# Two gated layers with a sparse expert stage: keys zeroed by ScalarE, a second one-hot table, quarter loads in another order, six rows of a token in one run

**Profile.** The page is one execution under the profiler, slowest core; times in us unless marked ns, Lnnn a source line. Parts: engine busy times, 40 slices in busy tenths (PEclk is TensorE's granted clock), DMA queues, the critical chain, the costliest instruction groups (busy, mean ns, idle before and its releaser), DMA issues.

```text
span 599.6 us, 9300 instructions
## 1 busy us (share of the span) xinstructions
PE 507.7 (85%) x2296; PEld 360.3 (60%) x2296; DVE 375.7 (63%) x1061; ACT 196.1 (33%) x417; POOL 223.2 (37%) x200
## 2 busy tenths in 40 slices
PE   5999748999999789999889772989999999999700
PEld 1544327878888367778777351657776667667500
DVE  6699995555665887878689760334454544444348
ACT  0200025443343345466435020323444333333300
POOL 4377930100000000013331721657777754434434
PEclk9799959999999999999899787989999999999955
DMA  7321022043331000001170339995666544444396
GB/s 236 99 52 26 2 52 71 27 130 119 122 96 54 0 2 0 0 1 63 37 192 10 106 92 285 280 264 170 176 172 173 179 156 127 134 138 128 126 295 200
DMA packets 63666, 68.84 MB, mean 115 GB/s; under 512 B 6445, under 2 KB 56221, under 8 KB 63493
## 3 DMA queue, kind: packets, MB, share of 16 engines
q1 hardware_dynamic: 55461, 47.88, 28.3%
q0 software_dynamic: 6096, 17.44, 9.2%
q10 hardware_dynamic: 2064, 3.01, 1.4%
HBM read 55.67 MB, written 12.64 MB: 114 GB/s over the span
## 4 chain that ended last, share of the span: by engine, by line
PE 58%; DVE 20%; issue 10%; DMA 6%; POOL 3%; ACT 2%; DVEq 1%; POOLq 0%; SPq 0%; ACTq 0%
PE psum L1404 14%; PE psum L1647 12%; PE psum L1666 9%; PE psum L1424 5%; PE psum L1571 4%; PE psum L1561 4%; DMA xh<-token_rows,V_words 3%; DVE mem L865 3%; DVE X L1334 3%; DVE nt L826 2%; PE psum L1656 2%; PE psum L1584 2%; POOL pair_rows L523 1%; PE psum L1344 1%; DMA mem<-pair_rows 1%
## 5 line engine op out<-in xcount | busy, mean ns | idle before, releaser
L1647 PE MATMUL psum<-mem 128*128 x316 | 114.0, 485 | 5.6 <-DVE mem L1095 5.4
L523 POOL DMA_INDIRECT pair_rows<-mem,V_words x79 | 79.8, 1010 | 90.7 <-ACT mem L779 78.9
L1666 PE MATMUL psum<-mem,V_words 88*128 88x256 f32 x316 | 84.3, 390 | 15.8 <-issue 12.6
L503 POOL TENSOR_TENSOR w_lo<-w_raw,w_hi 128x512 fp32r<-128x512 f32 (+1 forms) x13 | 13.9, 1089 | 183.6 <-ACT w_hi L620 158.1
L1647 PEld LDWEIGHTS psum<-mem 128*128 128x128 f32 x316 | 59.6, 198 | 36.2 <-issue 16.6
L1666 PEld LDWEIGHTS psum<-mem,V_words 88*128 88x128 f32 x316 | 54.9, 194 | 22.1 <-issue 13.6
L779 ACT ACTIVATE mem<-psum,weight 128x256 f32<-128x256 f32 x79 | 37.4, 473 | 77.8 <-PE psum L1666 77.8
L517 POOL DMA_INDIRECT xh<-token_rows,V_words x48 | 52.2, 1087 | 24.7 <-issue 12.9
L1095 DVE COPY mem<-x_all 128x256 f32 x79 | 25.1, 318 | 56.3 <-PE psum L1647 43.3
L1404 PE MATMUL psum<-xT_hi,w_hi 128*128 128x512 f32 x120 | 48.7, 405 | 4.4 <-DVE mem L1122 2.9
L772 ACT ACTIVATE V_words<-psum 128x176 f32<-128x176 f32 x79 | 25.1, 317 | 72.3 <-PE psum L1647 71.3
(11 more groups left out here) (212 smaller groups left out, 945.2 us busy)
## 6 DMA issues: line engine op xcount, KB each, us to landing
mem<-in_w_dram SPq DMA_DIRECT2D x79, 176.0 KB
mem<-in_w_dram SPq DMA_DIRECT2D x44, 256.0 KB, 5.4
mem<-pair_rows SPq DMA_DIRECT2D x8, 768.0 KB, 10.3
w_raw<-in_w_dram SPq DMA_DIRECT2D x13, 384.0 KB, 3.0
mem<-comb_rows SPq DMA_DIRECT2D x8, 512.0 KB, 3.7
mem<-lag_rows_dram SPq DMA_DIRECT2D x16, 128.0 KB, 3.1
pair_rows<-mem,V_words POOLq DMA_INDIRECT x79, 3.3
V_words<-in_ctx_v_dram ACTq DMA_DIRECT2D x1, 1088.0 KB, 7.5
```

The costliest lines, as they stand in the source:

```text
L523: pool.indirect_dma_start(pair_rows, bass.IndirectOffsetOnAxis(ap=scatter_ids[:, c:c + 1], axis=0), ys[j % NY], None, bounds_check=K1 * T ...
L1647: mm = pe.matmul(bank[GU_BANK[j % 2]][:, 0:2 * M1].rearrange("p (n m) -> p n m", n=2), xs[j % 2][:, c, :], wq_units[:, bass.ds(u + c * QE, ...
L1666: mm = pe.matmul(bank[Y_BANK[j % 2]][:, 0:D], hTs[j % 2][0:MC, c, :], wd[k][0:MC, c, :], start=c == 0, stop=c == KT - 1)
```

**Starting point.**

- time, median of 3 runs: 597.64 us (597.64 to 601.21)
- profiled execution: 601.29 us, its span 599.6 us
- busy PE, DVE, ACT, POOL: 507.7, 375.7, 196.1, 223.2 us
- chain that ended last: PE 58%, DVE 20%, issue 10%, DMA 6%, POOL 3%, ACT 2%
- DMA: 68.84 MB, mean 115 GB/s
- granted TensorE clock, 75 to 90 us: 0.59
- granted TensorE clock, 362 to 374 us: 0.71
- PE busy, 362 to 374 us: 0.55 us

**Task.**

```python
x = x + tanh(g_xattn[0]) * L0_xattn(ctx, ctx, layernorm(x), ssm_kernel, D, 8)   # long convolution, 16 heads
x = x + tanh(g_ffn[0])   * L0_ffn(layernorm(x), ...)                            # 8 experts, 2 a token, 4 shared parts
x = x + tanh(g_xattn[1]) * L1_xattn(layernorm(x), ctx, ctx)                     # causal attention, 16 heads of 16
x = x + tanh(g_ffn[1])   * L1_ffn(layernorm(x), ...)                            # 32 experts, 6 a token, shared part

# L1_ffn, after the choice of six experts a token:
combine = zeros((T, E)).at[arange(T)[:, None], topk_idx].add(topk_w)
g = einsum('th,ehm->etm', xf, gate_w)          # M = 176
u = einsum('th,ehm->etm', xf, up_w)
eo = einsum('etm,emh->eth', silu(g) * u, down_w)
routed = einsum('te,eth->th', combine, eo)
```

**Modification.** The block keys are zeroed by eight activations of ScalarE in place of one memset of GpSimd. The first key-value products wait for the first normalized row, and the first convolution comes after the transposes on TensorE. A second one-hot table (visit by pair) gives the scatter rows directly, in place of a product with the owners of slots and a sum over its diagonal. Quarter 1 is loaded as soon as this table is read from its buffers, the later quarters after the scatter rows are ready. The rows of a pair lie at 6 x token + k, so that a token's six rows form one run of 6 KB; they are loaded by sequence, summed with one reduction and added to X on VectorE, and ScalarE's queue stores the output by sequence. Filler matmuls of TensorE get other shapes and counts.

```diff
@@ sync
-            sp.wait_ge(pool_kbd0, 1)
+            sp.wait_ge(kbd_zeroed, KBD_PARTS)
...
-            sp.wait_ge(slots_ready, 1)
-            sp.wait_ge(scatter_ready, 2)
+            sp.wait_ge(visits_ready, 1)
             load_quarter(1)
+            sp.wait_ge(scatter_ready, 1)
+            sp.wait_ge(owners_ready, 1)
             sp.wait_ge(x_new, 12)
...
-            for q in range(B // 2):
-                for b in range(2):
-                    sp.dma_start(pair_in[:, q, :, b * D:(b + 1) * D],
-                                 pair_rows[0:K1 * T].rearrange("(k b s) d -> b s k d", k=K1, b=B)[2 * q + b]).then_inc(pairs_loaded[q], 16)
-            for q in range(B // 2):
-                sp.wait_ge(x_new, 12 + 4 * (q + 1))
-                sp.dma_start(out[2 * q:2 * q + 2].rearrange("b s d -> s b d"), X[:, 2 * q:2 * q + 2, :]).then_inc(out_done, 16)
+            for b in range(B):
+                sp.dma_start(pair_in[:, b].rearrange("p k d -> p (k d)"),
+                             pair_rows[b * S * K1:(b + 1) * S * K1].rearrange("(s k) d -> s (k d)", k=K1)).then_inc(pairs_loaded[b], 16)
@@ gpsimd
             pool.wait_ge(in_kT[0], 16)
+            pool.wait_ge(norm_ready, 1)
             products(0, 0, 0, 1).then_inc(kv_begun, 1)
...
-            pool.memset(KBD[:], 0.0).then_inc(pool_kbd0, 1)
...
-            for q in range(B // 2):
-                pool.wait_ge(pairs_loaded[q], 32)
-                for k in range(0, K1 - 2, 2):
-                    pool.tensor_tensor(pair_in[:, q, k], pair_in[:, q, k], pair_in[:, q, k + 1], ALU.add).then_inc(pairs_added, 1)
@@ scalar
+            blocks = mem[:, 0:KBD_WORDS].rearrange("p (n w) -> p n w", n=KBD_PARTS)
+            for n in range(KBD_PARTS):
+                act.activation(blocks[:, n], ident[:, 0:1].broadcast_to([P, KBD_WORDS // KBD_PARTS]), ACT.Copy, scale=0.0).then_inc(kbd_zeroed, 1)
...
+            for g in range(GROUPS_B):
+                token_hot(g, hotV, tokV, hotV_ready, tokV_ready)
...
+            for b in range(B):
+                act.wait_ge(out_ready, b + 1)
+                act.dma_start(out[b], X[:, b, :]).then_inc(out_done, 16)
@@ vector
+            def visit_hot(g):
+                some = slice(g * PG, (g + 1) * PG)
+                dve.wait_ge(pool_steps, 3)
+                dve.tensor_tensor(hotV[g], visit_steps, visit_bf[:, some].unsqueeze(1).broadcast_to([P, NV, PG]),
+                                  ALU.is_equal).then_inc(hotV_ready, 1)
...
-            def owned_rows():
-                dve.wait_ge(tokens_read, 1)
-                link(dve.tensor_reduce(slot_row, picked_row.rearrange("p k c -> p c k"), AX.X, ALU.add))
-                link(dve.tensor_tensor(owned_row[:, E1 - 1:NV, :], slot_hot[:, E1 - 1:NV, :], over(slot_row, E1), ALU.mult))
-
-            def visit_rows(v0, v1):
-                c0, c1 = NV - v1, NV - v0
-                diagonal = owned_row[:, c0:c1, 0:1].rearrange("p c o -> p (c o)")
-                diagonal = bass.AP(diagonal.tensor, diagonal.offset, [*diagonal.ap, [E1 + 1, E1]])
-                link(dve.tensor_reduce(visit_row[:, c0:c1], diagonal, AX.X, ALU.add))
...
+            def scatter_rows():
+                dve.wait_ge(visits_read, 1)
+                link(dve.tensor_reduce(visit_row, picked_row.rearrange("p k v -> p v k"), AX.X, ALU.add))
...
             dispatch()
+            for g in range(GROUPS_B):
+                visit_hot(g)
             visits()
             gather_tokens()
-            slot_rows()
-            owners()
+            dve.wait_ge(expert_ready, 3)
             for p in range(B // 2):
                 add_pair(p, L[1]["yT_ready"], 3, 8, ROWS_BANK[p])
+            owners()
+            visit_rows()
+            visit_x(0)
             for j in range(AHEAD):
                 tile_weight(j)
-            dve.wait_ge(expert_ready, 3)
-            visit_x(0)
             visit_x(1)
-            owned_rows()
+            scatter_rows()
...
+            for b in range(B):
+                dve.wait_ge(pairs_loaded[b], 16)
+                dve.tensor_reduce(pair_sum[:, b], pair_in[:, b].rearrange("p k d -> p d k"), AX.X, ALU.add).then_inc(pairs_added, 1)
+                dve.wait_ge(x_new, 12)
+                dve.wait_ge(pairs_added, b + 1)
+                dve.tensor_tensor(X[:, b], X[:, b], pair_sum[:, b], ALU.add).then_inc(out_ready, 1)
@@ tensor
-            keep_clock(3, 0, X[:, 0:2, :].rearrange("p b d -> p (b d)"))
-            convolve(0, 0, 16, first=True)
+            keep_clock(6, 0, X[:, 0:2, :].rearrange("p b d -> p (b d)"))
             for h in range(NHALF):
                 transpose_norm(0, h, [h, 2 + h])
+            convolve(0, 0, 16, first=True)
...
-            keep_clock(4, 3, spare)
+            for _ in range(4):
+                pe.matmul(bank[3][0:64, 0:2 * M1], ident[:, 0:64], spare[:, 0:2 * M1], start=True, stop=True)
+                pe.matmul(bank[3][64:128, 0:2 * M1], ident[:, 64:128], other[:, 0:2 * M1], start=True, stop=True)
+            for _ in range(2):
+                for g in range(4):
+                    rows = slice(32 * g, 32 * g + 32)
+                    pe.matmul(bank[g][:, 0:D], ident[rows, :], spare[rows, 0:D], start=True, stop=True)
...
-            keep_clock(6, 7, spare)
+            for _ in range(3):
+                for g in range(4):
+                    cols = slice(32 * g, 32 * g + 32)
+                    pe.matmul(bank[7][cols, 0:2 * M1], ident[:, cols], (spare, other)[g % 2][:, 0:2 * M1], start=True, stop=True)
...
+            slot_table(bank[0][:, 0:K1 * NTILE], NTILE, hotW, tokW, tokW_ready).then_inc(slots_ready, 1)
+            slot_table(bank[1][:, 0:K1 * NV], NV, hotV, tokV, tokV_ready).then_inc(visits_ready, 1)
+            keep_clock(3, 3, w_raw[:, 0, 0:HALF])
```

More of the change, by code:

```diff
@@ L71 @@
 SPAN = NV + E1 - 1
-FIRST_VISITS = 16
 CODE = 32 * SLOTS
@@ L80 @@
 KBD_WORDS = B * KT * (P // C_HD) * S
+KBD_PARTS = 8
 ARENA = 15 * 1024
@@ L199, in build @@
         rank_steps = carve(mem, place, SLOTS, PG, dt=BF16)
-        hotW, tokW = [], []
+        hotW, tokW, hotV, tokV = [], [], [], []
         for _ in range(GROUPS_B):
@@ L205, in build @@
         tile_steps = carve(mem, place, NTILE, PG, dt=BF16)
+        assert place[0] <= 2 * quarter, place
+        place = [2 * quarter]
+        for _ in range(GROUPS_B):
+            same = [place[0]]
+            hotV.append(carve(mem, place, NV, PG, dt=BF16))
+            tokV.append(carve(mem, same, NV, PG, dt=F16))
+        visit_steps = carve(mem, place, NV, PG, dt=BF16)
         after_slot = carve(mem, place, NTILE, E1 + 1, dt=BF16)
-        pick_rows = carve(mem, place, K1, NTILE)
-        picked_row = carve(mem, place, K1, NTILE)
+        pick_rows = carve(mem, place, K1, NV)
+        picked_row = carve(mem, place, K1, NV)
         spare_rows = carve(mem, place, NV + 1)
-        owned_row = carve(mem, place, SPAN, E1)
         assert place[0] <= KBD_WORDS, place
         place = [0]
-        pair_in = carve(mem, place, B // 2, K1, 2 * D)
+        pair_in = carve(mem, place, B, K1, D)
+        pair_sum = carve(mem, place, B, D)
         assert place[0] <= QUARTERS * quarter
@@ L234, in build @@
         hs = [carve(V_words, place, M1) for _ in range(2)]
-        pair_code, pair_tile, pair_rank = (carve(V_words, place, PAIRS, dt=U32) for _ in range(3))
-        tile_bf, rank_bf = (carve(V_words, place, PAIRS, dt=BF16) for _ in range(2))
+        pair_code, pair_tile, pair_rank, pair_expert = (carve(V_words, place, PAIRS, dt=U32) for _ in range(4))
+        tile_bf, rank_bf, expert_bf, visit_bf = (carve(V_words, place, PAIRS, dt=BF16) for _ in range(4))
         gather_ids = carve(V_words, place, NTILE, dt=U32)
@@ L239, in build @@
         spare_ids, visit_row = (carve(V_words, place, NV) for _ in range(2))
-        slot_token, slot_row = (carve(V_words, place, NTILE) for _ in range(2))
+        slot_token = carve(V_words, place, NTILE)
         sel = carve(V_words, place, B, E1, dt=BF16)
-        code_at = carve(V_words, place, B, E1)
+        code_at = rt[7]
         assert place[0] <= B * C_HEADS * (C_HD + 1), place
@@ L267, in build @@
         in_toep = [sem(f"in_toep{k}") for k in range(TOEP)]
-        pool_const, pool_kbd0 = sem("pool_const"), sem("pool_kbd0")
+        pool_const, kbd_zeroed = sem("pool_const"), sem("kbd_zeroed")
         dve_step = sem("dve_step")
@@ L283, in build @@
                  "sc_done", "h_done", "sel_ready", "hhi_done", "hlo_done", "y_bank", "y_copied", "yT_ready", "x_full")
-        L = [{name: sem(f"{name}{n}") for name in names} for n in range(2)]
+        unused = [("logits_kept", "sel_ready"), ("router_in", "router_act", "comb_T", "comb_copied", "comb_out", "sc_done")]
+        L = [{name: sem(f"{name}{n}") for name in names if name not in unused[n]} for n in range(2)]
         w_in = [[sem(f"w_in{n}_{k}") for k in range(2)] for n in range(2)]
@@ L295, in build @@
         xs_ready = sem("xs_ready")
```

(88 more changed lines are left out.)

**Predicted.** The prediction saw four stages with different bounds, VectorE setting the early end. Terms -12.7 (clearing), -3 (products), +1 (fillers), +2 (routing), -15 (quarter 1), +4 (end) sum to -24, giving 574 us, range 564 to 586.

**Outcome.** Faster: a run takes 3.9% less time than it did.

The changed kernel takes 575.75 us, the median of 4 runs (574.12 to 577.0), beside 598.6 us (597.64 to 601.21) for the kernel before: a ratio of 0.961, 95% interval 0.9568 to 0.9652. It is faster by 22.9 us by the medians; the forecast was 574 us. The two profiled executions lie 27.2 us apart in span (599.6 and 572.4), because the one of before is the longest of its runs and the one of after the shortest; stages are compared by their marks in these two traces.

The account below looks back on a forecast made before the run.

Parts of the forecast that it names:

- The clearing gives back 12.7 us: Early stage: zeroing block keys on ScalarE instead of GpSimd frees VectorE's 12.87 us operation, giving back about 12.7 us.
- The products behind the first norm row, 3 us: Early stage: holding first key products spares statistics steps some 5 us, but delays products and first convolution; net gain 3 us.
- The fillers, +1 us: Early stage: the new filler matmuls on TensorE may cost 1 us.
- The second table, +2 us before the gather: Middle routing: four more VectorE compares ahead of the gather, about 3 us, partly hidden by reordering; net cost 2 us.
- Quarter 1 earlier, -15 us: Middle: quarter 1's load and visit 3's weights behind it move 17 us earlier; contention with first gathers leaves 15 us gain.
- The end, +4 us: End: the striding reduction plus add takes eight times 3.4 us, 27 us, against VectorE's 19.17; counted as 4 us cost.
- The rival: Whole kernel: slower, 606 us, if loads collide with gathers, fillers and routing cost 10, reduction doubles (+23); chance of slower 0.02.

**Why the prediction was right.**

The kernel went from 598.6 to 575.75 us, and two waits of TensorE explain it. The first is the 12.87 us in which a small statistics operation of VectorE stood under GpSimd's 13.75 us memset of the block keys: with the memset put back alone the kernel took 588.81 us, 12.1 us more than the changed one scaled to the same chip, and the stretch of the trace that holds it grew by 12.75 us. The second is the wait of visit 3 for its down weights, which stood in SyncE's queue behind the 13 issues for quarters 1 and 2: with quarter 1's load alone held back to its old distance from the first gather (21.9 us, before 22.75), the wait returned with 16.35 us and the kernel took 592.08 us, 15.1 us more. Together 27 us; the second table and the new end, 2.6 us each by the traces, bring it down to about 22, where 22.9 us were measured. The scaling leaves each timed difference about 2.5 us either way, so the two agree.

The forecast was a sum of six terms, -24 us in all. The two large ones had the right mechanism and came out near their size. Of the small ones the products gave next to nothing, the fillers cost nothing that shows, and the end cost less than forecast. Point by point:

- **The clearing gives back 12.7 us.** It did: 12.1 us by the times with it put back, 12.75 us by the stretch from the first weighing of the convolution to TensorE's transposes (62.14 us with the memset, 49.39 in five traces without). VectorE's operation fell from 12.87 to 0.17 us. Nothing later took it back.
- **The products behind the first norm row, 3 us.** This step failed by its size: the wait that it named went away, but no gain of 3 us followed. The first weighing of the convolution starts 0.6 us earlier in the two traces compared, and in five traces of this code it starts from 19.93 to 21.84 us, 20.58 in the mean, where it was 20.73 before; the second norm's transposes come 0.6 us earlier still than the memset explains. The statistics ran without GpSimd beside them and the norm rows began 4.7 us earlier (10.91 against 15.60), but the products were let go by the first of eight rows and then stood against the other seven, which took 5.69 us for 2.67. With the products behind all eight rows they took 2.67 us again, and the weighing started at 17.56 us, 2.4 us ahead of the earliest of the five.
- **The fillers, +1 us.** They cost nothing that shows: the 12 matmuls of 32 output columns took 1.98 us and TensorE waited 3.17 us behind them. In the trace of the changed kernel about 1 us is lost right behind this wait: the granted clock was 0.50, the lower of its two levels (1.2 GHz), from 69 to 74 us, where it had been 0.57 in the same work before, and the first gate-up products started slow. The fillers are not shown to be the reason: from the transposes to the second group of gate and up products it is 10.23 us here and 9.07 before, but another trace with the same code, the same fillers and the same wait of 3.17 us has 0.66 and 9.04 us. The Trainium skill, TensorE: Matmul & The Clock Gate, section Part 3: Packing small matmuls, says that small matmuls on different tiles of the array can run at once. The trace agrees: earlier fillers of the same 352 columns, but only two column groups, start a pair of records every 0.29 us, so by estimate 24 records would be 3.5 us in pairs and 7 us one after another, where four groups took 1.98.
- **The second table, +2 us before the gather.** It cost 2.6 us from the codes to the first gather (13.68 against 11.04 us), of which four compares on VectorE are 2.33.
- **Quarter 1 earlier, -15 us.** From the first gather it was 19.6 us up to the fifth scatter and 18.0 us up to the last; by the times, with the load put back, 15.1 us. The forecast moved the load by 17 us and took 2 us off for its collision with the first gathers. It went out 18.75 us sooner (4.0 us behind the first gather instead of 22.75), and by the marks only 1.4 us were given back between the fifth and the 25th scatter, where the later quarters load. The diagonal's 3.75 us reduction on VectorE is gone, but its own time was not the gain: with the shorter routing kept and the load late, 16.2 of the 18.0 us were gone again. It mattered as what the load waited for.
- **The end, +4 us.** It was +2.6 by the traces and 2.5 us by the run with the old end. What binds it is what the forecast named: the reduction, which reads its six terms 1 KB apart, took 2.73 us for 1536 elements (2.9 forecast), with the addition 3.18 us a sequence (3.4 forecast). The forecast's own figures, 27 us in place of 19.17, make 8 us more and not the 6 that it gives as the most. VectorE worked 6.3 us longer (25.5 us), and 3.3 of these came back because its first operation starts 4.05 us behind the first load and no longer 7.32. The loads of 6 KB runs are fast, 363 GB/s from 541 to 550 us, and gain nothing while VectorE is behind them. With three additions over neighbours in place of the reduction, a sequence took 2.32 us and the stretch from the first load to the end 24.9 us instead of 31.7.

One difference between the two traces is in no term, and it is not the change's. At the start of the second expert stage the granted clock was 0.80 and 0.72 from 282 to 289 us, where the same work before had 0.58 and 0.50 (295 to 302 us), and the router's 16 products took 2.40 us instead of 3.45; the marks differ by some 1.5 us more after this stage than ahead of it. But with the changed kernel's code up to there, three traces have 0.76 in the seven microseconds from these products on and two have 0.59 and 0.52; from the second group of gate and up products to the codes of the pairs it is 226.5 to 226.6 us in the three, 227.9 and 228.1 us in the two, and 228.2 us before. Why the clock is granted one way or the other is left open.

Against the medians' 22.9 us the sum is 1 us too large, against the traces' 27.2 us it is 3.5 us short. That it comes so near is in part luck, as misses cancelled: the products gave 2 to 3 us less than forecast, the end cost 1.4 us less and the fillers 1 us less, and the load gave as much as forecast by the times and 3 us more by the traces.

The rival, that the kernel would end slower, at 606 us, asked for a reduction at twice the estimate, serial fillers and a load that only collides with the gathers. None of the three came. Its own terms do not make 606 either: 597.64 - 12.7 + 10 + 23 is 618 us.

**What to carry to other kernels.**

Look down the trace for a tiny operation with a long bar on VectorE, and at what GpSimd does under it: a clearing that nobody waits for yet can hold VectorE and TensorE behind it, and moving it to an idle engine paid nearly its full length here. Let GpSimd go behind the last of a run of VectorE's operations, not behind the first. Where one queue issues both a big prefetch and small loads that the next step needs, the price of the prefetch is when it is issued; a chain of small operations ahead of it was worth here what it delayed in the queue, not its own length. When a load is made cheaper, look at who consumes it: here the loads became three times quicker to issue while the end grew longer, because the reduction that consumes them takes longer than the additions did. And before a difference of 1 or 2 us between two traces is put down to a change, look at the same stretch in other traces with the same code: here one stage differed by 1.5 us with nothing changed in it.

**What the runs showed of the hardware.**

- Sums over distant terms are slow on VectorE. The reduction over terms 1 KB apart took 2.73 us for 1536 elements, 1.78 ns each, the one over the diagonal before 3.75 us for 2016, 1.86 ns each; the reduction over neighbours in the convolution takes 1.21 us for 1024, 1.18 ns each. Between 132 bytes and 1 KB the distance made little difference. No run varies the distance alone: the three add 6, 32 and 8 terms a sum. The Trainium skill, SBUF — State Buffer, section Door 1: The DMA port swizzle, tells of 16-byte lines and a penalty for each access that goes to a new one; these rows agree.
- Interleaved, the hold-up between VectorE and GpSimd costs nearly the sum of both. Eight norm rows of 0.33 us and three products lasting 4.0 us, begun in the middle of each other, took VectorE 5.69 us; one after the other they took 2.67 and 3.89, 6.56 together.
- A load issued 18.75 us earlier, into a stretch with 86 GB/s of traffic (330 to 350 us before; 259 GB/s from 320 to 338 us after), cost little that shows: the first visit's gate activation comes 12.13 us behind the first gather, where it came 11.65 us behind it before, and visit 3's down product waits for nothing.
